# One load of fifteen block experts, and a third of the high parts made on VectorE, in a two-layer fused kernel

**Profiler page.** How to read it: one execution, slowest core, us unless ns; L and a number is a source line. 1 busy time by engine, 2 the same in 40 slices (tenths; PEclk the granted TensorE clock), 3 DMA queues, 4 the chain that set the end, 5 groups by cost and what they waited for, 6 DMA issues and landing times.

```text
span 358.5 us, 6000 instructions
## 1 busy us (share of the span) xinstructions
PE 309.1 (86%) x2009; PEld 158.1 (44%) x2009; DVE 252.0 (70%) x694; ACT 183.1 (51%) x370; POOL 166.6 (46%) x189
## 2 busy tenths in 40 slices
PE   0988899867999999999879999999999997559992
PEld 0333444444444434546844444433335264217871
DVE  5997979785577787536578999566667675804873
ACT  3264865943866666450169532554451621008990
POOL 4732954790977788875100100632232500830665
PEclk9999999955899999999998999999999996869998
DMA  7930000310000000300000000012123000143010
GB/s 233 302 77 0 0 3 0 117 74 2 1 2 2 0 3 0 107 14 3 1 0 2 1 2 1 2 59 64 59 68 112 0 2 0 60 125 97 25 37 3
DMA packets 12686, 14.89 MB, mean 42 GB/s; under 512 B 2912, under 2 KB 9067, under 8 KB 12528
## 3 DMA queue, kind: packets, MB, share of 16 engines
q1 hardware_dynamic: 11792, 12.92, 11.8%
q0 software_dynamic: 864, 1.58, 1.3%
HBM read 12.82 MB, written 4.01 MB: 47 GB/s over the span
## 4 chain that ended last, share of the span: by engine, by line
PE 38%; DVE 9%; issue 8%; ACT 8%; POOL 5%; POOLq 0%; ACTq 0%; DVEq 0%
PE ps L1736 6%; PE ps L644 5%; ACT stage L1590 5%; POOL el L560 4%; PE ps L462 4%; PE ps L682 2%; PE ps L656 2%; PE ps L677 2%; DVE qT L772 2%; PE ps L687 2%; PE ps L665 2%; PE ps L631 2%; PE ps L1771 1%; PE ps L455 1%; PE ps L452 1%
## 5 line engine op out<-in xcount | busy, mean ns | idle before, releaser
L560 POOL TENSOR_TENSOR el<-e,eh 128x512 f16<-128x512 f32 x40 | 45.5, 1157 | 22.1 <-ACT eh L550 21.2
L547 ACT ACTIVATE e<-ps 128x512 f32<-128x512 f32 x40 | 24.8, 620 | 30.0 <-PE ps L405 14.9
L772 DVE TENSOR_REDUCE qT<-ps 128x2 f32<-128x308 f32 x64 | 26.9, 469 | 17.6 <-PE ps L644 17.6
L1421 POOL TENSOR_TENSOR big<-stage,big 128x512 f16<-128x512 f32 x16 | 18.4, 1170 | 39.3 <-ACT big L1561 39.3
L572 DVE TENSOR_REDUCE mx<-ps 128x2 f16<-128x308 f32 x64 | 27.9, 480 | 9.0 <-PE ps L391 8.4
L644 PE MATMUL ps<-kT,big 64*128 64x308 f32 x128 | 27.8, 467 | 1.1 <-DVE qT L772 0.8
L1439 POOL DMA_INDIRECT out<-work,ids_i x15 | 16.2, 1081 | 22.7 <-DVE work L1288 16.1
L1608 PE MATMUL ps<-stage,ctxT 128*128 128x512 f32 x48 | 24.7, 662 | 1.4 <-DVE work L1088 1.2
L1736 PE MATMUL ps<-big,work 128*128 128x512 f16 x96 | 22.8, 394 | 2.7 <-DVE work L1135 2.7
L550 ACT ACTIVATE eh<-ps 128x512 f16<-128x512 f32 x40 | 25.0, 624 | 0.0
L405 PE MATMUL ps<-qT,kT 128*128 128x512 f16 x64 | 20.6, 412 | 4.2 <-ACT eh L550 4.2
(11 more groups left out here) (276 smaller groups left out, 733.7 us busy)
## 6 DMA issues: line engine op xcount, KB each, us to landing
stage<-w_in SPq DMA_DIRECT2D x16, 256.0 KB, 2.8
sorted_tokens<-unused_in SPq DMA_DIRECT2D x1, 1927.5 KB, 13.5
stage<-wdown_in SPq DMA_DIRECT2D x1, 1024.0 KB, 4.8
work<-sorted_tokens SPq DMA_DIRECT2D x3, 258.0 KB, 4.7
stage<-wk_in SPq DMA_DIRECT2D x1, 512.0 KB, 3.4
pay<-x_in SPq DMA_DIRECT2D x1, 512.0 KB, 7.5
stage<-wv_in SPq DMA_DIRECT2D x1, 512.0 KB, 8.3
stage<-wq_in SPq DMA_DIRECT2D x1, 512.0 KB, 8.7
```

Source lines behind the costliest of these rows:

```text
L547: act.activation(e32[:, slot, :], ps[:, s_bank(i), :], ACT.Exp).then_inc(s_e, 1)
L560: pool.tensor_tensor(el[:, g % 2, slot, :], e32[:, slot, :], eh[:, g % 2, slot, :], ALU.subtract).then_inc(s_el, 1)
L772: dve.tensor_reduce(mx1[:, g % 2, t, 2 * u:2 * u + 2], ps[:, max_bank(TB * g + t, u), 0:2 * M].rearrange("p (j m) -> p j m", j=2), AX.X, A ...
```

**Old kernel.**

| what | value |
|---|---|
| time, median of 3 | 361.26 us (360.51 to 363.81) |
| profiled execution | 360.36 us, span 358.5 us |
| busy in the span | PE 309.1 us (86%), DVE 252.0 (70%), ACT 183.1 (51%), POOL 166.6 (46%) |
| 300 to 310 us | PE 6.94, DVE 8.23, ACT 0.22, POOL 4.56 busy; granted clock 0.79 |
| 310 to 320 us | PE 1.98, DVE 2.49, ACT 0.49, POOL 5.68; clock 0.72 |
| 320 to 330 us | PE 9.12, DVE 2.86, ACT 6.50, POOL 0.00; clock 0.94 |
| 330 to 340 us | PE 10.00, DVE 8.16, ACT 9.81, POOL 5.51; clock 1.00 |
| 340 to 350 us | PE 9.91, DVE 7.89, ACT 9.81, POOL 6.42; clock 1.00 |

**Computes.**

```python
# x: 2 x 512 tokens of 128; 8 experts, hidden 512
x = x + jnp.tanh(g_xattn[1]) * _L1_xattn_ref(ctx_1024, ctx_1024, _layernorm(x, axis=-1), ...)
x = x + jnp.tanh(g_ffn[1]) * _L1_ffn_ref(_layernorm(x, axis=-1), ...)

def _L1_ffn_ref(x, Wr, br, W1, b1, W2, b2):
    route_logits = jnp.einsum('bsd,de->bse', x, Wr) + br
    routing_weights = jax.nn.softmax(route_logits, axis=-1)
    selected_expert = jnp.argmax(routing_weights, axis=-1)
    out = jnp.zeros_like(x)
    for e in range(num_experts):
        h = jax.nn.gelu(jnp.einsum('bsd,dh->bsh', x, W1[e]) + b1[e], approximate=False)
        y = jnp.einsum('bsh,hd->bsd', h, W2[e]) + b2[e]
        out = jnp.where((selected_expert == e)[..., None], y, out)
    return out
```

**Patch.** TensorE's 15 loads of expert numbers become one call that loads all 15. For blocks 2, 5, 8, 11 and 14 the high part of the activations is copied by VectorE instead of ScalarE, right before the subtraction; the semaphores that count high parts are split by engine.

```diff
+        s_h1d = sem("hidden1_hi_dve")
...
+        def hi_by_dve(b):
+            return b % 3 == 2
+
+        def hi_done(b):
+
+            return sum(hi_by_dve(i) == hi_by_dve(b) for i in range(b + 1))
...
                 if b < NB:
-                    dve.wait_ge(s_h1h, b + 1)
                     if b >= 4:
                         dve.wait_ge(s_y1, b - 3)
+                    if hi_by_dve(b):
+                        dve.wait_ge(s_h1, HC1 * (b + 1))
+                        dve.tensor_copy(hT[:, b % 4, 0, :], h32[:, b % 4, :]).then_inc(s_h1d, 1)
+                        dve.wait_ge(s_h1d, hi_done(b))
+                    else:
+                        dve.wait_ge(s_h1h, hi_done(b))
                     dve.tensor_tensor(hT[:, b % 4, 1, :], h32[:, b % 4, :], hT[:, b % 4, 0, :], ALU.subtract)\
                        .then_inc(s_h1l, 1)
...
-                act.wait_ge(s_h1, HC1 * (b + 1))
-                if b >= 4:
-                    act.wait_ge(s_y1, b - 3)
-                act.activation(hT[:, b % 4, 0, :], h32[:, b % 4, :], ACT.Copy).then_inc(s_h1h, 1)
+                if not hi_by_dve(b):
+                    act.wait_ge(s_h1, HC1 * (b + 1))
+                    if b >= 4:
+                        act.wait_ge(s_y1, b - 3)
+                    act.activation(hT[:, b % 4, 0, :], h32[:, b % 4, :], ACT.Copy).then_inc(s_h1h, 1)
...
-            expert = [pe.value_load(bexp_i[0:1, b:b + 1], min_val=0, max_val=E1 - 1) for b in range(NB)]
+            _, expert = nc.values_load_multi_w_load_instructions(bexp_i[0:1, 0:NB], engines=[pe.engine], min_val=0, max_val=E1 - 1)
```

**Effect.** Change in run time: -1.4%.

The changed kernel takes 355.14 us (median; 354.64 to 356.38) against 360.88 us before: ratio 0.9856, 95% interval 0.9823 to 0.989. Ratios and intervals are taken over fast runs alone, so they differ a little from the quotient of the two medians. Measured again, together with the experiments, the ratio was 0.9862 (0.9816 to 0.9908). The profiled execution took 356.38 us, span 354.6 us.

What follows compares the result with a forecast made beforehand. The prediction took TensorE's register loads, then transfers behind GpSimd's scatters, and the pace of the blocks as bounds: 361.26 less 6 and less about 0.7 gives 354.6 us, range 352.0 to 358.0.

Steps and rivals of the forecast that it cites:

- The pause is the register loads: Last stage, TensorE's 8.16 us between picking groups: 15 loads, about 0.54 us each; one load brings first GELU 6 to 9 us earlier.
- way to slower: TensorE's 8.16 us are mostly bounds checks and stay, VectorE's five copies, 3.5 us, lie on the path: 364.5 us; chance 0.04.
- Picking matmuls faster without the pause: Last stage, TensorE: the picking matmuls may also run faster once the pause is gone; no size given.
- The transfers as a bound of about 6 us: Before the blocks: six loads behind GpSimd's scatters, issued from 319.17, first landing near 323.9, limit the gain to about 6 us.
- Little from ScalarE's relief: Blocks of the last stage: moving five high copies to VectorE gains 0 to 1 us; GpSimd's scatters, some 1.6 us each, follow.
- the term at the front: Start of the last stage, before the blocks: about 6 us gained, the rest becoming a wait for transfers.

**Why the prediction came out right, and which of its steps did not.**

**The main cause.** The change is faster because TensorE's queue spends 4.0 us less on getting 15 expert numbers into registers, at a place where the first GELU, and with it the work on the blocks, has to wait for it: the queue stands between the two groups of matmuls that pick out tokens. With the one load alone, and all copies left on ScalarE, the kernel took 356.59 us against 361.29 us before; the first GELU and the last output scatter both came 3.93 us earlier, counted as all such distances here from VectorE's cast of the slot numbers. The copies on VectorE alone gave 358.98 us, with 0.51 us of it seen in the last stage.

**The pause is the register loads: right, but half of its content was missed.** The prediction put TensorE's 8.16 us of idle time without a named releaser, between the two groups of picking matmuls, down to 15 loads, 0.54 us each, and took one load instead at well under 2 us, for which no row of the kernel before gave a price. The 15 loads with their checks took 10.2 us, 0.69 us each; the first two of these us lay under the first group. The load measured 1.97 us for 15 numbers (0.30 us for one), and behind it 15 range checks of 0.29 us each remained. The second picking group started 4.03 us earlier, and the first GELU 3.93 us, not the 6 to 9 us that were forecast. The prediction named the checks only in its way to slower; they were a part of the cost that stays. (That way's 364.5 us is not quite its own sum: 361.26 and 3.5 give 364.8.) With the checks left out the second group started 5.53 us after the cast of the slot numbers, against 9.6 with them and 13.66 before.

**Picking matmuls faster without the pause: not in this change.** The second group took 5.31 us against 5.22 before; the granted clock was 0.68 in it, after 3.89 us of idle. In all five profiles that have a pause, of 2.55 to 8.16 us, the group took 5.22 to 5.33 us. Only with the pause gone did it take 3.62 us at a granted clock of 1.00. The stretch of the group in the changed kernel, and in the one without the range checks (columns: length of the stretch; busy us of PE, PEld, DVE, ACT, POOL; granted clock; DMA share, GB/s):

```profile
314.70:320.00 5.30, 5.30 (x19) 2.16 (x20) 0.00 (x0) 0.00 (x0) 2.59 (x3) 0.68 0.29 99
```

```profile
308.70:312.30 3.60, 3.60 (x21) 1.72 (x20) 2.60 (x7) 0.60 (x1) 2.87 (x3) 1.00 0.20 73
```

So each row is at or between TensorE's two levels, 1.2 and 2.4 GHz. The Trainium skill ("TensorE: Matmul & The Clock Gate", Part 1) says of the clock that "the default state is throttled, and activity releases the throttle"; the trace agrees, with 0.68 after the pause and 1.00 right behind other matmuls.

**The transfers as a bound of about 6 us: wrong for this change.** The prediction expected the first GELU to be so early that the six transfers of sorted tokens, bound to GpSimd's scatters, would stop VectorE and TensorE: issued at 319.17 us, the first landing 4.7 us later, they would let VectorE's first residual work come 6 us earlier and no more. In the changed kernel the first residual work came 4.13 us earlier and shows no wait for them. The bound also lay elsewhere: 4.7 us is the median of three transfers, and when the range checks were left out as well the first landed within 3.1 us of its issue. Only there did the transfers become the limit: waits of 2.6 and 2.9 us for DMA, and the first residual work 7.25 us earlier than in the kernel before, 3.1 us earlier than in the changed kernel although the first GELU was 5.8 us earlier.

**Little from ScalarE's relief: right, with the wrong engine named.** The prediction counted 0 to 1 us for five of the 15 blocks' copies moved from ScalarE to VectorE, because VectorE would be nearly full and GpSimd's output scatters would need some 1.6 us each (its rows, 16.2 and 6.6 us for 15, give 1.52). The copies on VectorE took 0.48 us each, not 0.69. VectorE did become about as full as ScalarE, 8.98 and 8.99 us busy of the ten from 330 us on, but the chain of waits shows which engine set the pace. Before, GELU blocks on ScalarE follow each other at 1.69 us:

```profile
338.41 1.13 ACT stage L1590 x4
...
340.10 1.13 ACT stage L1590 x4
...
341.79 1.13 ACT stage L1590 x4
```

In the changed kernel it is TensorE, without a gap, 0.67 + 0.21 + 0.77 = 1.65 us for the 21 matmuls of a block:

```profile
336.97 0.67 PE ps L1808 x12
337.64 0.21 PE ps L1817
337.85 0.77 PE ps L1822 x8
338.61 0.67 PE ps L1808 x12
339.28 0.21 PE ps L1817
339.49 0.77 PE ps L1822 x8
```

Relieved of one copy in three, ScalarE would need less than 1.69 us; TensorE gives only 0.04 us of that per block. GpSimd is not the limit: at the end, with their inputs ready, the scatters follow each other at 1.28 us in the changed kernel:

```profile
348.68 0.98 POOL L1452 DMA_INDIRECT out<-work,ids_i  x1 [0.65 <-DVE work L1301]
349.96 0.98 POOL L1452 DMA_INDIRECT out<-work,ids_i  x1 [0.30 <-issue]
351.25 0.98 POOL L1452 DMA_INDIRECT out<-work,ids_i  x1 [0.30 <-issue]
```

**The sum.** The forecast was 6 us at the front and about 0.7 us in the blocks, 354.6 us; the time is 355.14 us. The last stage of the profile shows 3.93 and 0.66 us, 4.59 in all. The ratio gives 5.2 us with an interval of 4.0 to 6.4 us, which holds the 4.59. So the term at the front was too large by 2 us, and the range was wide enough to hold that. That the forecast time lies within 0.6 us of the measured one is in part luck: its largest term was set by transfers that held up nothing, while what did set it, the checks that stay, was counted at nothing.

**What stays open.** The copies alone gained 0.9 to 2.8 us in time, but 0.51 us in the last stage of one profile. In six profiles the last stage began between 303.1 and 305.1 us, in code that is the same, so single profiles cannot tell where the rest lies.

**What to carry to other kernels.**

Idle time of an engine whose releaser is only "issue" should be looked up by its line of code: register loads and their range checks stand there with counts and durations, and each kind is removed by a different edit. Loading many numbers by one instruction pays where the queue of the engine is on the path, but the checks of each number stay unless they are left out too, which wants another guarantee that the numbers are in range. Before relieving the busiest engine of a pipeline, add up the time of the next one for each block: here 1.69 us on ScalarE stood above 1.65 us on TensorE, so taking away 0.63 us in every third block was worth a few hundredths per block.

**What the runs showed of the hardware that was not expected.**

- A load of 15 numbers from SBUF into TensorE's registers takes 1.96 to 1.97 us in four profiles, a load of one 0.30 us (the first of the 15 took 0.68 us); the range check of a number costs 0.29 us from one to the next, nearly as much as a single load.
- Register work in TensorE's queue runs under matmuls that were issued before it: the load of 1.96 us left no idle time between the two groups of matmuls when no checks followed it.
